# Attention with a fused feed-forward layer: P.V of two groups of heads stacked in one PSUM bank

**Profile.** How to read it: one execution, slowest core, us unless ns; L and a number is a source line. 1 busy time by engine, 2 the same in 40 slices (tenths; PEclk the granted TensorE clock), 3 DMA queues, 4 the chain that set the end, 5 groups by cost and what they waited for, 6 DMA issues and landing times.

```text
span 91.6 us, 3095 instructions; the slowest of 8 cores (90.6 to 91.6 us)
## 1 busy us (share of the span) xinstructions
PE 83.3 (91%) x1264; PEld 48.8 (53%) x1264; DVE 70.2 (77%) x212; ACT 59.0 (64%) x92; POOL 28.5 (31%) x60
## 2 busy tenths in 40 slices
PE   5999999999999899999998999998997999999700
PEld 2243654445635344487444676453684898648600
DVE  4587098998599998989999989999557349884630
ACT  0475592466859988489895698976769840287500
POOL 7998958991071010045014110105100500000000
PEclk9999999999999999999999999999999999999985
DMA  1940585682898699354262360100100000000030
GB/s 39 191 125 5 36 162 145 56 216 42 119 142 269 91 228 260 77 50 43 79 59 45 70 52 4 26 8 5 27 9 0 7 0 7 0 0 0 0 95 23
DMA packets 8957, 6.44 MB, mean 70 GB/s; under 512 B 2829, under 2 KB 8846, under 8 KB 8942
## 3 DMA queue, kind: packets, MB, share of 16 engines
q1 hardware_dynamic: 8606, 6.03, 35.4%
q10 hardware_dynamic: 336, 0.20, 0.9%
HBM read 4.60 MB, written 1.48 MB: 66 GB/s over the span
## 4 chain that ended last, share of the span: by engine, by line
PE 62%; DVE 22%; DMA 4%; issue 3%; ACT 3%; POOL 0%; SPq 0%; DVEq 0%
DVE ps_max L1086 16%; PE ps_max L592 11%; PE ps_out L709 9%; PE ps_exp L652 6%; DMA rb_sb<-rel_bias 4%; PE ps_out L553 3%; PE ps_max L553 3%; PE ps_exp L569 3%; PE ps_exp L659 2%; PE ps_max L846 2%; PE ps_misc L709 2%; DVE maxes L1086 2%; PE ps_out L800 2%; PE ps_max L717 2%; PE ps_exp L676 2%
## 5 line engine op out<-in xcount | busy, mean ns | idle before, releaser
L1086 DVE CUSTOM_DVE_ANT_0 ps_max<-ps_max,bias_tab 128x512 f32<-128x512 f32 x64 | 42.8, 711 | 3.3 <-PE ps_max L592 2.2
L892 ACT ACTIVATE probs<-ps_exp 128x1024 f32<-128x1024 f32 x28 | 28.5, 1024 | 9.0 <-PE ps_exp L659 8.8
L592 PE MATMUL ps_max<-k_stack,q_stack 96*32 96x512 bf16 x256 | 27.4, 384 | 1.3 <-DVE maxes L1086 1.0
L652 PE MATMUL ps_exp<-q_stack,k_stack 116*32 116x512 bf16 x224 | 23.8, 381 | 0.1
L709 PE MATMUL ps_out<-probs,v_sb 128*32 128x256 f32 (+1 forms) x200 | 17.8, 405 | 0.0
L659 PE MATMUL ps_exp<-band_tab,bc_bits 96*32 96x144 bf16 (+2 forms) x224 | 17.1, 240 | 0.0
L592 PEld LDWEIGHTS ps_max<-k_stack,q_stack 96*32 96x32 bf16 x256 | 7.8, 93 | 13.7 <-DVE maxes L1086 8.8
L659 PEld LDWEIGHTS ps_exp<-band_tab,bc_bits 96*32 96x32 bf16 x224 | 8.3, 98 | 3.4
L1284 POOL CAST shift_parts<-maxes 128x8 bf16<-128x8 f32 x8 | 1.5, 189 | 26.7 <-issue 16.1
L652 PEld LDWEIGHTS ps_exp<-q_stack,k_stack 116*32 116x32 bf16 x224 | 8.3, 95 | 1.9 <-DMA q_stack<-shift_rows 0.8
L1086 DVE DVE_READ_ACCUMULATOR2_ANT maxes<- 128x1 f32 x64 | 8.9, 140 | 0.0
(11 more groups left out here) (148 smaller groups left out, 123.3 us busy)
## 6 DMA issues: line engine op xcount, KB each, us to landing
bias_tab<-bias_line_dram SPq DMA_DIRECT2D x8, 128.0 KB, 4.6
k_stack<-k_image SPq DMA_DIRECT2D x6, 96.0 KB, 2.8
q_stack<-q_image SPq DMA_DIRECT2D x12, 48.0 KB, 2.5
band_tab<-band_line_dram SPq DMA_DIRECT2D x3, 180.0 KB, 4.8
q_stack<-qconst SPq DMA_DIRECT2D x2, 144.0 KB
w_sb<-weights SPq DMA_DIRECT2D x2, 128.0 KB, 3.4
y<-y_sb SPq DMA_DIRECT2D x2, 128.0 KB, 2.3
k_image<-parts SPq DMA_DIRECT2D x1, 192.0 KB, 4.0
```

Of the source, the lines that this page charges most:

```text
L592: mm = pe.matmul(ps_max[n % 2][c * CHUNK:(c + 1) * CHUNK, :], q_stack[0:MAX_ROWS, 2 * p + a, first:first + CHUNK], k_stack[0:MAX_ROWS, p, ...
L652: pe.matmul(ps_exp[e % 2][c * CHUNK:(c + 1) * CHUNK, a, :], k_stack[0:EXP_ROWS, p, first:first + CHUNK], q_stack[0:EXP_ROWS, 2 * p + a, :] ...
L892: nc.scalar.activation(probs[g % 2][:, p % 2, :, kb, :], ps_exp[e % 2][:, :, :], ACT.Exp).then_inc(exped, 1)
L1086: nc.vector.tensor_tensor_reduce(ps_max[n % 2][:, :], ps_max[n % 2][:, :], window, 1.0, -3.0e38, ALU.add, ALU.max, maxes[p % 2][:, a, qb:q ...
```

**Starting point.**

| | us |
|---|---|
| median of 3 runs (lowest, highest) | 92.76 (92.73, 92.96) |
| the profiled execution, its own time | 93.46 |
| its span on the slowest core, 7 | 91.6 |
| spans of the other cores | 90.6 to 91.2 |

**Reference program.**

```python
x = x + attention(layernorm(x))      # x: (8, 512, 128), float32
x = x + ffn(layernorm(x))

# attention: 16 heads of 8 channels
scores = q @ k.T / sqrt(8) + rel_bias[bucket(k_pos - q_pos)]
out = softmax(scores) @ v            # (512, 8) per head
out = concat(out) @ wo.T + bo

# ffn: x_prev is x shifted by one position
r = sigmoid((mu_r*x + (1-mu_r)*x_prev) @ W_r.T)
k = (mu_k*x + (1-mu_k)*x_prev) @ W_k.T
ffn = r * (relu(k)**2 @ W_v.T)
```

**Change tried.** Two groups now share 32 rows of a bank, as a stack: an even group's weights in `v_sb` stay in columns 0 to 8 of its 32, an odd group's are in columns 16 to 24. So groups 0 and 1 accumulate in `ps_out`, group 0 on rows 0 to 8 of each 32 and group 1 on rows 16 to 24, and only one copy, one inversion (two sums for each block of 32) and one multiply follow for both. The inversion of that first stack stands at ticks 66 to 68. Groups 2 and 3 accumulate in `ps_misc` and `ps_out`, half by half, and are divided from there as the last group was. Group 2's steps start one unit later (ticks 59 to 71), and its first step waits for the last shift copy out of `ps_misc`, which only the last group did. `o_packed`, its memset and its eight DMAs are gone, and the projection has two terms.

```diff
-PACKED_GROUPS = 2
+STACKED = 2
+STACKS = GROUPS // STACKED
+STACK_ROWS = QUAD // STACKED
+LATE_PV_UNITS = (6, 7, 8, 9, 10, 11, 12)
...
-        o_t = [sb(f"o_t{g}", [P, LEN]) for g in range(GROUPS)]
-        o_packed = sb("o_packed", [P, LEN])
+        o_t = [sb(f"o_t{s}", [P, LEN]) for s in range(STACKS)]
-        inverse_t = sb("inverse_t", [P, QUADS])
+        inverse_t = sb("inverse_t", [P, QUADS, STACKED])
...
             for g in range(GROUPS):
-                units = LAST_PV_UNITS if g == LAST else PV_UNITS
+                units = LAST_PV_UNITS if g == LAST else LATE_PV_UNITS if g == STACKED else PV_UNITS
...
-                if p == 5:
-                    sp.wait_ge(o_packed_zeroed, 1)
-                    pack_output(0)
-            pack_output(1)
...
                     kb, first, end = PV_STEPS[step]
                     products = [(ps_out, kb, first, end)]
+                    if g >= STACKED:
+                        products = [(last_bank[half], kb, max(first, half * HALF), min(end, (half + 1) * HALF))
+                                    for half in range(HALVES) if first < (half + 1) * HALF and half * HALF < end]
                     pe.wait_ge(exped, 2 * NB * g + NB + kb + 1)
                 if step == 0:
                     if g == 0:
-                        pe.wait_ge(v_ready, 1)
+                        pe.wait_ge(v_ready, GROUPS)
                         pe.wait_ge(shift_placed, 2 * FIRST_LOADED)
-                    elif g == LAST:
+                    elif g == STACKED:
                         pe.wait_ge(shift_copied, PAIRS - len(DIRECT_PAIRS))
-                        pe.wait_ge(o_copied, LAST)
-                    else:
-                        pe.wait_ge(o_copied, g)
+                        pe.wait_ge(o_copied, 1)
...
-                                       start=kb == 0, stop=kb == NB - 1 and (g == LAST or end == LEN))
+                                       start=kb == 0 and g % STACKED == 0,
+                                       stop=kb == NB - 1 and g % STACKED == STACKED - 1 and (g == LAST or end == LEN))
...
-            pe.wait_ge(o_packed_loaded, 16 * GH * PACKED_GROUPS)
-            pe.wait_ge(o_normed, LAST)
+            pe.wait_ge(o_normed, 1)
             pe.wait_ge(exped, EXP_UNITS)
             for half in range(HALVES):
                 project_output(half, 0)
-                project_output(half, PACKED_GROUPS)
                 pe.wait_ge(last_o_normed, half + 1)
-                project_output(half, LAST).then_inc(out_projected, 1)
+                project_output(half, 1).then_inc(out_projected, 1)
...
-                    act.wait_ge(v_filled, 1)
-                    nc.scalar.activation(v_sb[:, :, :, 0:HD], ps_out[:, :].rearrange("p (n h d) -> p n h d", n=NB, h=HEADS),
-                                         ACT.Copy).then_inc(v_ready, 1)
+                    act.wait_ge(v_filled, GROUPS)
+                    for g in range(GROUPS):
+                        heads, row = slice(GH * g, GH * (g + 1)), STACK_ROWS * (g % STACKED)
+                        nc.scalar.activation(v_sb[:, :, heads, row:row + HD],
+                                             ps_out[:, :].rearrange("p (n h d) -> p n h d", n=NB, h=HEADS)[:, :, heads, :],
+                                             ACT.Copy).then_inc(v_ready, 1)
...
-                g = normed_group_at(t, 1)
-                if g is not None and g != LAST - 1:
-                    act.wait_ge(pv_done, len(PV_STEPS) * (g + 1))
-                    nc.scalar.activation(o_t[g][:, :], ps_out[:, :], ACT.Copy).then_inc(o_copied, 1)
+                if normed_at(t, 1):
+                    act.wait_ge(pv_done, len(PV_STEPS) * STACKED)
+                    nc.scalar.activation(o_t[0][:, :], ps_out[:, :], ACT.Copy).then_inc(o_copied, 1)
...
-                nc.vector.reciprocal(inverse_t[:, b], sums_t[:, b, HD]).then_inc(sums_inverted, 1)
+                nc.vector.reciprocal(inverse_t[:, b, :], sums_t[:, b, HD::STACK_ROWS]).then_inc(sums_inverted, 1)
...
-                if normed_group_at(t, 1) == LAST - 1:
-                    dve.wait_ge(pv_done, PV_BEFORE_LAST)
-                    nc.vector.tensor_copy(o_t[LAST - 1][:, :], ps_out[:, :]).then_inc(o_copied, 1)
                 for n, step in enumerate(steps):
-                    g = normed_group_at(t, 3 + n)
-                    if g is not None:
+                    if t == MAX_TICKS + 2 + n:
                         if n == 0:
-                            dve.wait_ge(o_copied, g + 1)
-                        elif n == 2 and g > 0:
-                            dve.wait_ge(o_normed, g)
-                        step(0, 1, g)
+                            dve.wait_ge(o_copied, 1)
+                        step(0, 1, 0)
...
-            nc.gpsimd.memset(v_sb[:, :, :, HD:HD + 1], 1.0).then_inc(v_filled, 1)
+            for g in range(GROUPS):
+                row = STACK_ROWS * (g % STACKED) + HD
+                nc.gpsimd.memset(v_sb[:, :, GH * g:GH * (g + 1), row:row + 1], 1.0).then_inc(v_filled, 1)
...
-            nc.gpsimd.memset(o_packed[:, :], 0.0).then_inc(o_packed_zeroed, 1)
...
-                if p % 2 == 0 and p >= 4:
-                    multiply_inverse(p // 2 - 2)
-            multiply_inverse(LAST - 1)
+            multiply_inverse()
```

More of the change, by code:

```diff
@@ L397, in halved_unit, with normed_at @@
             return half, half_blocks(n)
-        def normed_group_at(t, lag):
-            pv = pv_unit_at(t - lag)
-            return pv[0] if pv is not None and pv[0] != LAST and pv[1] == len(PV_STEPS) - 1 else None
+        def normed_at(t, lag):
+            return pv_unit_at(t - lag) == (STACKED - 1, len(PV_STEPS) - 1)
         def max_tile(n):
@@ L1095, in transpose_sums @@
                 nc.vector.transpose(sums_t[:, b, :].rearrange("p b r -> p (b r)"),
-                                    (o_t[n] if n < LAST else last_bank[part])[:, b.start * QUAD:b.stop * QUAD]
+                                    (o_t[0] if n == 0 else last_bank[part])[:, b.start * QUAD:b.stop * QUAD]
                                     ).then_inc(sums_transposed, 1)
@@ L1176, in multiply_last @@
                 dve.wait_ge(inverse_spread, n + 1)
[L1177 removed]
+                nc.vector.tensor_tensor(o_t[1][:, cols], last_bank[half][:, cols], inverse_wide[:, cols],
                                         ALU.mult).then_inc(last_o_normed, 1)
@@ L1183, in _ @@
                 for step in steps + (multiply_last,):
-                    step(half, HALVES, LAST + half)
+                    step(half, HALVES, 1 + half)
             dve.wait_ge(x_acc_ready, 1)
```

39 lines of the change are left out of this document (15 added, 24 removed).

**Effect.** New time over old: 0.9835, so faster.

The changed kernel takes **91.19 us** (median of 4 runs, 91.10 to 91.43) against 92.75 (median of 4, 92.55 to 92.96) for the kernel before, run beside it: a ratio of 0.9835, 95% interval 0.9806 to 0.9865. The prediction was 91.7, faster, in a range from 91.1 to 92.6. The gain is 1.56 us where 1.0 was forecast. The profiled execution of the changed kernel took 91.14, with a span of 88.9 on core 5.

A forecast was written before the change was run, and what follows sets the result against it. VectorE and TensorE were taken to bound the loop in turns, with only two banks between them. Gains of 0.6 + 0.2 + 0.22 = 1.0 us, subtracted from the 92.76 median, gave 91.7, range 91.1 to 92.6.

The forecast's parts named there:

- The forecast case: Whole kernel: gains in the loop and at the end sum to 1.0 us, giving 91.7; chance 0.60.
- Inversion of group 0 out of the loop: Ticks 40 to 56: tile 43's matmul no longer waits for VectorE; gain 0.6 us, upper bound 0.76.
- Inversion of group 1, and the new wait: From tile 56: 0.6 us gain, less about 0.4 TensorE stall at tick 59 for ScalarE's shift copy; net 0.2.
- One more P.V step behind the last tile: Tick 71: 0.43 us step covered by TensorE's 0.59 idle before exponential 30's scores; cost 0, uncovered up to 0.43.
- Copies, setup, memsets: Removed output copies, value copy split in four, three more small memsets: all off the critical path or covered by idle; 0.
- The end: Output projection with two terms, not three: VectorE's second add comes earlier despite larger reciprocals; gain 0.22 us, bounds 0.1 and 0.32.
- The stores: Kernel's tail: no term forecast; removing eight `o_packed` transfers from SP's queue was put at 0, since nobody waited.
- the bank that is free in time: Tick 59: ScalarE copies pair 6's shift 0.4 us earlier, second stretch gains 0.6; 1.4 in all, 91.3; chance 0.18.
- TensorE is the bound: Loop: TensorE, or stalls at ticks 59 and 71, absorbs VectorE's gain; only the end's 0.22 stays, 92.5; chance 0.14.
- The falling clock: Before the FFN: a gap drops TensorE's clock to 1.2 GHz, first weight matrix's matmuls 1.9 us slower, 93.6; chance 0.08.

**Why the prediction was right.**

The forecast case came out, and its time missed by 0.5 to the high side. Step by step:

- **Inversion of group 0 out of the loop: 0.6 forecast, 0.61 measured.** Walking TensorE's queue with the rows of that place gave the right figure, and the difference of two stretches (0.76) was rightly taken for an upper bound.
- **Inversion of group 1, and the new wait: 0.2 forecast, 0.18 measured.** The forecast took 0.6 of gain less 0.4 of stall. Both terms stand: the inversions moved without the stacking gave 0.62 (5.98 to 5.36), and the stall is 0.47, of which the swapped halves give back 0.46. The 0.75 that the inversion costs when it is put back without a stall is a different figure: there group 2's first step stands at tick 59, in the kernel before at 57.
- **One more P.V step behind the last tile: 0 forecast.** The idle time before exponential 30's scores went from 0.59 to 0.24 (0.15 expected), and ScalarE's three exponentials stayed dense. The stretch behind tile 63 is 0.06 longer. That is not this step: it stands already at GpSimd's split of the last maxima, ahead of it, and the kernel whose inversions were only moved has it too, with the P.V of before. Why GpSimd starts 0.06 later stays open. In every experiment the multiply comes behind that split, and in every one the split is the late one.
- **Copies, setup, memsets: 0 forecast.** ScalarE's four value copies took 0.79 together where the one had taken 0.60, and tiles 0 to 24, among which they fall, take 18.03 in both kernels. The memsets lie ahead of tile 0, which starts at 15.4 to 15.9 before, and after at 15.5 to 15.6 on three cores and earlier on the others.
- **The end: 0.22 forecast, 0.39 measured.** The mechanism was right, as the third term put back shows, and the term was mis-sized. I put the first statistics 0.10 later than before, for the two larger reciprocals, and the second add their whole duration of 0.49 behind them. Counted from the last transpose of sums, the statistics start at 2.04 after and 2.06 before, so nothing of the 0.10 shows: that is 0.12. The first half's reciprocal cannot count, as the second half's transpose waits for the end of P.V in both kernels, and the second's is taken up ahead of the first add, which stands 1.60 behind the transpose in both. And the add overlaps the end of the statistics and comes 0.44 behind their start (77.25 to 77.69), which is 0.05 more. Together they are the missing 0.17.
- **The stores: not in the sum.** This is the step that failed. The text has the eight transfers at 0 because nobody waited for them. That nobody did is right. That their removal is therefore worth nothing is wrong: it moved SP's instruction packet off the place beside the second store (-0.8 in the span) and to the end (+0.45 outside it). With -0.35 for both, 0.17 more at the end and 0.06 less behind tile 63, the 1.0 becomes 1.5.

Of the rivals, the bank that is free in time is refuted by the stall of 0.47. That TensorE is the bound is refuted by the first two stretches, where VectorE now waits for TensorE and the ticks are still faster by 0.8 in all. The falling clock is a true mechanism that had no gap to work on. The range held the time near its lower end, 0.1 above it, and with no term for the stores in it that is partly luck: with the bank free in time the kernel took 90.57, and the rival had put that at 91.3.

**What to carry to other kernels.**

When two waits stand close together on one engine, price them together: here taking one away was worth 0.46 or nothing, depending on whether the other was there. When an accumulation takes over a bank that another engine still has to empty, start with the part that goes to the free bank. Whatever is added to or taken from a queue that issues the last stores moves its instruction packets as well; look where they fall before crediting a change in the tail to the work removed.

**What was not expected of the hardware.**

**A packet of SP's own instructions beside a store.** Where it falls there, the issue of two stores takes 1.15 us instead of 0.84, the last data packets wait until it is through (1.50 on one core), and the tail is 0.7 to 0.8 longer. It came and went with a single instruction more or less in the queue, as the table above shows.

**How late the clock falls.** With four warm matmuls the idle time of 1.72 was over at 80.79, yet the clock was down only about 0.9 later, from some 81.7 on (its mean is 0.92 in the window up to 82 and 0.50 in the next). The cost thus fell on the matmuls of the FFN and not on the transposes next to the gap. And two of eight cores running the same code did not lose it. In the Trainium skill the throttled state is the default and activity releases it (TensorE: Matmul & The Clock Gate, Part 1: The HAM clock gate). These runs agree, and by that rule I ought to have expected the loss, and did not.

**A start of two kinds.** Within one execution of the changed kernel the first maximum tile starts at 14.85 to 14.91 on five cores and at 15.50 to 15.62 on three. TensorE's timeline of the changed kernel, on core 5:

```profile
6.05 2.77 PE L544 MATMUL ps_max<-warm 128*64 128x512 bf16 x6
```

And on core 2:

```profile
5.37 1.48 PE L544 MATMUL ps_max<-warm 128*64 128x512 bf16 x6
```

The same six matmuls take 0.46 each on one and 0.25 on the other, nearly a factor of two, and the clock row gives 1.00 for both, so here it does not show which level was in force. The slowest core started late in both profiled executions, so this is not part of the difference. It can make a single execution shorter, when none of the cores starts late; no run here isolates that.
